# Both 16-head attentions: three bf16 parts per operand against fp32r rows in lanes of 32

## What was changed

Each head has one lane of 32 partitions: three blocks of 8 features (queries high, low, high; keys high, high, low, both as fp32r) and two rows for the negated maximum in two terms (ones on the keys' side). Four lanes fill the 128 partitions, so a score matmul contracts over 32 rows. In the causal attention the projection writes the rows where they are used, with no trip through HBM; groups 1 to 3 are projected inside the attention stage, while the first group's maxima are taken. The encoder still stores its rows and loads them back, for other reasons of layout. The first pass does keys 0 to 511 of two lanes into two adjacent banks, with one reduction over both, and the rest of the keys one lane at a time. The negated maxima are transposed and added to the query rows by VectorE. The causal mask is a matmul in both passes, and GpSimd's clearing is gone; the matmuls of zeros are gone in the causal attention and are one per item in the encoder.

```diff
-        self.q_slot = [phase.sb(f"q_slot{s}", [128, LANES, NC], BF16) for s in range(self.slots)]
-        self.k_slot = [phase.sb(f"k_slot{s}", [128, lanes.per_group, L], BF16) for s in range(self.slots)]
+        self.q_slot = [phase.sb(f"q_slot{g}", [128, NC], F32R) for g in range(lanes.groups)]
+        self.k_slot = [phase.sb(f"k_slot{g}", [128, L], F32R) for g in range(lanes.groups)]
...
+    def cut(self, act, acc, m, g, part, high, cut_done):
+        kind = self.early["row_kind"]
+        act.activation(part, acc, ACT.Identity, bias=self.kind_bias[:, 0, m, g:g + 1],
+                       scale=kind[:, m, 0:1]).then_inc(cut_done, 1)
+        act.activation(high, acc, ACT.Identity, bias=self.kind_bias[:, 1, m, g:g + 1],
+                       scale=kind[:, m, 1:2]).then_inc(cut_done, 1)
...
 def causal_qkv(nc, tag, sbuf, h, early, narrow):
-            cut_parts(dve, None, dve, cuts, 0, acc, rest, acc_done, left, cut, len(items))
+            for i, (m, at) in enumerate(items):
+                into = narrow.k_slot[0] if m else narrow.q_slot[0]
+                dve.wait_ge(cut_done, 2 * i + 2)
+                dve.tensor_tensor(into[:, at:at + NC], part[i][:], high[i][:].bitcast(F32), ALU.subtract
+                                  ).then_inc(rows_done, 1)
...
 def narrow_attention(...):
-        for lanes_at in (((3, 0, 1, 2),) if causal else ((0, 1), (2, 3))):
-            for qt in range(Q_TILES):
-                keys = q_at + (qt + 1) * 128 if causal else L
-                firsts += [("max", g, qt, lane, k0, min(NC, keys - k0)) for k0 in range(0, keys, NC)
-                           for lane in lanes_at]
+    tiles = [(g, m, at) for g in range(1, groups) for m, at in ((1, 0), (1, NC), (0, 0))] if causal else []
+        for qt in range(Q_TILES):
+            for pair in range(2):
+                firsts.append(("max", g, qt, 2 * pair, 2, NC))
+                firsts += [("max", g, qt, 2 * pair + e, 1, keys(qt) - NC) for e in range(2)]
...
-        lead = min(turn_at[0] + 18, NF)
+    lead = firsts.index(("turn", 0)) + 1
...
-        bank = [p.ps(f"bank{s}") for s in range(BANKS)]
+        ring = p.ps("ring", [128, RING, NC])
...
+            for k, (g, m, at) in enumerate(tiles):                      # on GpSimd
+                into = k_slot[g] if m else q_slot[g]
+                pool.wait_ge(cut_done, 2 * k + 2)
+                pool.tensor_tensor(into[:, at:at + NC], part[k % CUTS][:], high[k % CUTS], ALU.subtract
+                                   ).then_inc(rows_done, 1)
...
-                mm = pe.matmul(into[:, 0:width], q_slot[s][0:PRODUCTS, lane, chunk(qt, 128)],
-                               k_slot[s][0:PRODUCTS, lanes.head(lane), k0:k0 + width],
-                               start=True, stop=not diagonal)
+                for e in range(both):
+                    at, into = lane_rows(lane + e), ring[:, banks_of[m].start + e, :]
+                    mm = pe.matmul(into[:, 0:width], q_slot[g][at, chunk(qt, 128)], k_slot[g][at, k0:k0 + width],
+                                   start=True, stop=not diagonal)
...
-                for a in range(2):
-                    lane = 2 * pair + a
-                    mm = pe.matmul(e_bank[pair][:, a, 0:width], k_slot[s][0:ROWS, lanes.head(lane), chunk(kt, 128)],
-                                   q_slot[s][0:ROWS, lane, lo:], start=True, stop=True)
+                for e in range(2):
+                    at = lane_rows(2 * pair + e)
+                    mm = pe.matmul(e_bank[pair][:, e, 0:width], k_slot[g][at, chunk(kt, 128)], q_slot[g][at, lo:],
+                                   start=True, stop=not diagonal)
+                if diagonal:
+                    for e in range(2):
+                        mm = pe.matmul(e_bank[pair][:, e, 0:128], ident_bf[:], narrow.mask[:, 1, :], start=False,
+                                       stop=True)
...
-                    dve.tensor_copy(max_rows[s][:], from_bank[0:PARTS * 16, 0:128]).then_inc(taken, 1)
+                    dve.tensor_tensor(q_slot[g][:], from_bank[:, 0:NC], q_slot[g][:].bitcast(F32), ALU.add
+                                      ).then_inc(taken, 1)
...
-                    dve.tensor_reduce(maxima[:, k0 // NC, col:col + 1], from_bank[:, 0:width], AX,
-                                      ALU.max).then_inc(taken, 1)
+                    dve.tensor_reduce(maxima[:, s, at:at + both, 2 - both], ring[:, banks_of[m], 0:width],
+                                      AX, ALU.max).then_inc(taken, 1)
```

More of the change, by code:

```diff
@@ L1157, in head @@
     def head(self, lane):
-        return lane * self.per_group // LANES
+        return lane % self.per_group
 class Narrow:
[L1170 to L1173, removed]
-        self.q_slot = [phase.sb(f"q_slot{s}", [128, LANES, NC], BF16) for s in range(self.slots)]
-        self.k_slot = [phase.sb(f"k_slot{s}", [128, lanes.per_group, L], BF16) for s in range(self.slots)]
-        self.v_aug = phase.sb("v_aug", [128, lanes.heads, K_TILES, 32])
[L1177 to L1187, removed]
@@ new lines, in __init__ @@
+    def __init__(self, phase, dram, lanes, early):
+        self.dram, self.lanes, self.early = dram, lanes, early
+        self.q_slot = [phase.sb(f"q_slot{g}", [128, NC], F32R) for g in range(lanes.groups)]
+        self.k_slot = [phase.sb(f"k_slot{g}", [128, L], F32R) for g in range(lanes.groups)]
+        self.v_aug = phase.sb("v_aug", [128, lanes.heads, K_TILES, 32])
+        self.neg_wide = phase.sb("neg_wide", [128, Q_TILES, LANES, LANE])
+        self.kind_bias = phase.sb("kind_bias", [128, 2, 2, LANES])
+        self.ident_bf = phase.sb("ident_bf", [128, 128], BF16)
+        self.set = phase.sem("slots_set")
+        self.signed = phase.sem("signed")
+        if lanes.causal:
+            self.mask = phase.sb("mask", [128, 2, 128], BF16)
+        self.stored = [phase.sem(f"{m}_rows_stored") for m in "qk"]
+        self.keys_loaded = [phase.sem(f"keys_loaded{g}") for g in range(lanes.groups)]
+        self.queries_loaded = [phase.sem(f"queries_loaded{g}") for g in range(lanes.groups)]
@@ L1225, in load_keys @@
[L1225 to L1306, removed]
@@ new lines, in sign @@
+    def sign(self, pool, bias):
+        for kind in range(2):
+            for m in range(2):
+                pool.tensor_tensor(self.kind_bias[:, kind, m, :], bias[:, m, :],
+                                   self.early["row_kind"][:, m, kind:kind + 1].to_broadcast([128, LANES]),
+                                   ALU.mult).then_inc(self.signed, 1)
+        pool.tensor_copy(self.ident_bf[:], self.early.ident[:]).then_inc(self.set, 1)
+        if self.lanes.causal:
+            pool.tensor_copy(self.mask[:], self.early["causal_masks"][:]).then_inc(self.set, 1)
@@ new lines, in store, with load_keys @@
+    def store(self, engine, m, rows, i):
+        src = rows[LANE * i:LANE * i + LANE]
+        if m == 1:
+            dst = self.dram["enc_k_rows"][:, :, chunk(i, L // LANES)].rearrange("n r q -> r n q")
+        else:
+            dst = self.dram["enc_q_rows"][i // 2, :, :, chunk(i % 2, L // LANES)].rearrange("n r q -> r n q")
+        engine.dma_start(dst, src).then_inc(self.stored[m], 16)
+    def load_keys(self, engine, group):
+        src = self.dram["enc_k_rows"][2 * group:2 * group + 2].rearrange("n r t -> (n r) t")
+        for half in range(2):
+            engine.dma_start(self.k_slot[group][64 * half:64 * half + 64, :].bitcast(F32), src
+                             ).then_inc(self.keys_loaded[group], 16)
@@ new lines, in load_queries, with wait @@
+    def load_queries(self, engine, group):
+        for half in range(2):
+            src = self.dram["enc_q_rows"][half, 2 * group:2 * group + 2].rearrange("n r q -> (n r) q")
+            engine.dma_start(self.q_slot[group][64 * half:64 * half + 64, :].bitcast(F32), src
+                             ).then_inc(self.queries_loaded[group], 16)
+    def wait(self, pe, group, rows_done):
+        if self.lanes.causal:
+            if group:
+                pe.wait_ge(rows_done, 3 * group)
+            return
+        pe.wait_ge(self.keys_loaded[group], 32)
+        pe.wait_ge(self.queries_loaded[group], 32)
@@ L1461, in _ @@
         def _(act):
-            cut_parts(None, act, act, cuts, 0, acc, rest, acc_done, left, cut, SLOTS)
-            for i in range(PARTS):
-                act.wait_ge(cut[i], 2 * QUARTER)
-            for j in range(LANES):
-                narrow.store(act, 0, parts[0], j)
+            act.wait_ge(narrow.signed, 4)
+            for i, (m, c) in enumerate(items):
+                act.wait_ge(acc_done, i + 1)
+                if i >= SLOTS:
+                    act.wait_ge(rows_done, i - SLOTS + 1)
+                narrow.cut(act, acc[i % len(acc)][:, 0:MID], m, c, part[i % SLOTS][:, 0:MID],
+                           high[i % SLOTS][:], cut_done)
             act.wait_ge(table_done, 2)
             act.activation(table[:, 0:NC], table_acc[0][:], ACT.Copy).then_inc(table_copied, 1)
```

(164 more changed lines are left out.)

315 lines of the change are left out of this document (122 added, 193 removed).

## The program it belongs to

```python
def _L0_attn_ref(x, W_attn, b_attn, W_proj, b_proj):      # H, Hd = 16, 8
    q, k, v = jnp.split(x @ W_attn + b_attn, 3, axis=-1)  # each to (B, H, L, Hd)
    scores = jnp.einsum('bhqd,bhkd->bhqk', q, k) / jnp.sqrt(jnp.float32(Hd))
    scores = jnp.where(causal[None, None], scores, -jnp.inf)
    probs = jax.nn.softmax(scores, axis=-1)
    return jnp.einsum('bhqk,bhkd->bhqd', probs, v)... @ W_proj + b_proj

def _encoder_block(x, Wq, bq, Wk, bk, Wv, bv, Wo, bo, rel_bias, W1, b1, W2, b2):
    q, k, v = x @ Wq.T + bq, x @ Wk.T + bk, x @ Wv.T + bv
    qm = q.reshape(d_batch * NB_HEADS, q_len, d_head)     # no transpose: a "head" is 64
    km, vm = ...                                          # tokens x 16 pieces of 8 features
    att = jax.nn.softmax(jnp.einsum('nqd,nkd->nqk', qm, km), axis=-1)
    att_out = jnp.einsum('nqk,nkd->nqd', att + batch_pos, vm).reshape(...) @ Wo.T + bo
    att_block = layer_normalize(att_out + x)
    ff = (att_block @ W1.T + b1) @ W2.T + b2
    return layer_normalize(ff + att_block)

x = x + 0.5 * _L0_ffn_ref(...); x = x + _L0_attn_ref(_layernorm(x), ...)
x = x + 0.5 * _L0_ffn_ref(...); x = x + 0.5 * _L1_ffn_ref(...)
x = x + _L1_attn_ref(...);      x = x + 0.5 * _L1_ffn_ref(...)
```

## Where the time went without the edit

| | |
|---|---|
| time, median of 3 runs | 859.65 us (857.68 to 868.7) |
| the profiled execution's own time | 858.37 us |
| its span on the slowest core (all cores: 838.6 to 856.7) | 856.7 us |
| PE (TensorE) busy, share of the span | 697.4 us, 81% |
| DVE (VectorE) busy | 531.3 us, 62% |
| ACT (ScalarE) busy | 355.0 us, 41% |
| POOL (GpSimd) busy | 210.8 us, 25% |
| a1x, first to last matmul of the attention (from the timeline) | about 154 to 284 us |
| b1x, the same | about 581 to 690 us |

### Its profile

The page is one execution under the profiler, slowest core; times in us unless marked ns, Lnnn a source line. Parts: engine busy times, 40 slices in busy tenths (PEclk is TensorE's granted clock), DMA queues, the critical chain, the costliest instruction groups (busy, mean ns, idle before and its releaser), DMA issues. The chain is left out here.

```text
span 856.7 us, 11425 instructions; the slowest of 8 cores (838.6 to 856.7 us)
## 1 busy us (share of the span) xinstructions
PE 697.4 (81%) x3619; PEld 446.0 (52%) x3619; DVE 531.3 (62%) x1182; ACT 355.0 (41%) x737; POOL 210.8 (25%) x261
## 2 busy tenths in 40 slices
PE   8799983789999789883797799638899977768788
PEld 6577761333333477671444799412244365634787
DVE  2499964777750149675992588357986123657277
ACT  3255543025447235412473355250155722246265
POOL 2265512001101014168900364100100000600033
PEclk7899996678878789977799899877999976779899
DMA  3423014110100011224400365423320001310054
GB/s 86 138 87 110 1 25 104 40 43 15 30 2 1 1 56 57 76 88 121 124 15 1 94 129 112 111 45 72 64 48 1 16 3 35 92 39 1 3 120 85
DMA packets 39411, 49.05 MB, mean 57 GB/s; under 512 B 13487, under 2 KB 30063, under 8 KB 38967
## 3 DMA queue, kind: packets, MB, share of 16 engines
q1 hardware_dynamic: 38257, 47.14, 21.6%
q10 hardware_dynamic: 1094, 1.18, 0.5%
HBM read 44.28 MB, written 2.45 MB: 55 GB/s over the span
## 5 line engine op out<-in xcount | busy, mean ns | idle before, releaser
L1874 DVE TENSOR_REDUCE a1x_maxima<-a1x_bank 128x1 f32<-128x512 f32 (+3 forms) x128 | 68.8, 585 | 31.5 <-PE a1x_bank L1724 20.4
L1910 ACT ACTIVATE a1x_probs<-a1x_e_bank 128x1024 f32<-128x1024 f32 (+3 forms) x64 | 52.2, 866 | 78.6 <-PE a1x_e_bank L1796 78.5
L1874 DVE TENSOR_REDUCE b1x_maxima<-b1x_bank 128x1 f32<-128x512 f32 x96 | 59.9, 684 | 18.2 <-PE b1x_bank L1724 17.9
L1910 ACT ACTIVATE b1x_probs<-b1x_e_bank 128x1024 f32<-128x1024 f32 x48 | 46.5, 1024 | 48.5 <-PE b1x_e_bank L1796 48.4
L1724 PE MATMUL a1x_bank<-a1a_k_slot,a1a_q_slot 72*128 72x512 bf16 (+3 forms) x128 | 48.5, 404 | 1.0 <-DVE a1x_maxima L1874 1.0
L1686 POOL TENSOR_SCALAR_AFFINE_SELECT a1x_probs<-a1x_probs 128x256 f32<-128x256 f32 x32 | 12.9, 406 | 119.5 <-ACT a1x_probs L1910 119.2
L683 ACT ACTIVATE f1e_high<-f1e_hidden 128x512 fp32r<-128x512 f32 x36 | 22.8, 634 | 36.7 <-DVE f1e_hidden L703 36.6
L1796 PE MATMUL a1x_e_bank<-a1a_q_slot,a1a_k_slot 75*128 75x512 bf16 (+3 forms) x128 | 36.8, 392 | 0.8 <-ACT a1x_probs L1910 0.8
L1724 PE MATMUL b1x_bank<-b1a_k_slot,b1a_q_slot 72*128 72x512 bf16 x96 | 37.1, 400 | 0.0
L1722 PE MATMUL b1x_bank<-zero_bf 128*128 128x512 bf16 x52 | 22.1, 425 | 17.5 <-DMA b1a_q_slot<-scratch_enc_q_parts 17.2
L1810 PE MATMUL a1x_o_bank<-a1x_probs,a1a_v_aug 128*32 128x512 f32 (+3 forms) x256 | 34.7, 619 | 0.8 <-POOL a1x_probs L1686 0.8
(11 more groups left out here) (596 smaller groups left out, 1913.3 us busy)
## 6 DMA issues: line engine op xcount, KB each, us to landing
g_w_raw<-in_win_experts SPq DMA_DIRECT2D x32, 192.0 KB, 2.4
g1e_share<-scratch_combine SPq DMA_DIRECT2D x32, 192.0 KB, 4.0
f1e_share<-scratch_combine SPq DMA_DIRECT2D x9, 512.0 KB, 4.1
g2e_share<-scratch_combine SPq DMA_DIRECT2D x32, 128.0 KB, 3.3
f_w_raw<-in_moe_w SPq DMA_DIRECT2D x9, 384.0 KB, 3.3
a1a_k_slot<-scratch_causal_k_parts SPq DMA_DIRECT2D x12, 192.0 KB
f2e_share<-scratch_combine SPq DMA_DIRECT2D x9, 256.0 KB, 3.2
b1x_window<-scratch_bias_table SPq DMA_DIRECT2D x6, 320.0 KB, 5.9
```

The source lines that it names most:

```text
L1874: dve.tensor_reduce(maxima[:, k0 // NC, col:col + 1], from_bank[:, 0:width], AX, ALU.max).then_inc(taken, 1)
L1910: act.activation(probs[u % 2][:, 2 * pair:2 * pair + 2, 0:width], e_bank[pair][:, :, 0:width], ACT.Exp, scale=scale).then_inc(exp_done, 1)
```

## Timing with the edit

The kernel now needs 12.4% more time.

| | before | after |
|---|---|---|
| time, median | 861.25 us (4 runs) | 967.34 us (4 runs) |
| ratio of the times, 95% interval | | 1.124 (1.118 to 1.130): slower |
| the profiled execution's own time / its span | 858.37 / 856.7 us | 966.25 / 964.5 us |
| PE / DVE / ACT busy | 697.4 / 531.3 / 355.0 us | 792.1 / 523.4 / 365.8 us |
| mean granted clock of the cores | 0.863 to 0.894 | 0.755 to 0.773 |

The spans differ by 107.8 us, and the stage limits account for all of it: the causal attention starts 11.8 us earlier and takes 63.9 us longer, the encoder attention takes 56.6 us longer, and what lies between them and behind them is within 1 us.

A forecast was written before the change was run, and what follows sets the result against it. TensorE was taken to bound the stretches with both passes, VectorE after the change. Causal 10 + 8 + 10 = 28 us, encoder 4 and some 8 to 10, total about 41, less 5 kept back: 823 us, between 800 and 846.

The forecast's parts named there:

- TensorE's work per unit: Causal attention, both passes: second pass halves, 18 us saved; paired half of first pass some 7 more; mask matmuls take back about 5.
- The causal attention after its lead: Causal stretch behind the first maxima: 98 us become some 88, with VectorE bounding and the last eight units following ScalarE.
- the encoder's, put at 8 to 10 us less: Encoder attention: its 109 us lose some 8 to 10 by the causal scaling, with its maxima, 59.9 us, staying as a floor.
- Sooner start of the causal attention: Before the causal attention: no 12.8 us TensorE wait for query parts from HBM, so it starts about 10 us sooner.
- The 4 us forecast for the encoder's shorter chain of cuts: Encoder's query and key parts: the round trip through HBM stays but with fewer cuts, saving 4 us.
- The shorter lead: Causal stretch before the first exponential: only one group's maxima ahead, so 32 us shrink to some 24, less three groups' projections.
- coupling of pairs to three banks: Ring of three banks: 5 us kept back from the total saving of about 41 us.
- Two lanes at once halve the second pass: Causal second pass: 36.8 us for 128 matmuls halves if two lanes on different array rows run together, 18 us saved.
- VectorE's floor: Causal attention: maxima hardly shrink; three groups' maxima plus normalizing about 62 us, with ring waits about 70; VectorE then bounds.
- The other side: Whole kernel: paired matmuls do not overlap, thinner stream drops TensorE's clock from 0.81 to 0.5; about 885 us; slower 0.06.

## Afterwards

### Why the prediction was wrong

**Main cause.** The change replaces score matmuls over 72 and 75 rows by matmuls over 32, and TensorE's granted clock fell, where both passes run, from 0.81 (causal, on the slowest core; 0.97 to 1.00 on six others) and 1.00 (encoder) to 0.5, that is 1.2 GHz, in both attentions. With nothing but the rows of the score matmuls cut to 24 and 27, the kernel before fell to a clock of 0.50 while TensorE was busy 86.00 of 86.00 us of the encoder's two passes, and took 1018 us (one run) in place of 863. With nothing but the rows raised to 128 (the lanes' scores summed), the kernel after rose to a clock of 0.92 to 0.94 and took 901 us in place of 967. The step that failed is the third of the forecast, TensorE's work per unit: it was priced from durations taken at the old clock, and the clock was left to stand. The causal attention after its lead, put at 88 us in place of 98, took 157 (175.7 to 333.0 us), and the encoder's, put at 8 to 10 us less, took 56.6 more.

**Sooner start of the causal attention.** Forecast 10 us, for the trip through HBM that goes; measured 11.8. Right. The 4 us forecast for the encoder's shorter chain of cuts did not show: from the end of the one attention to the first score matmul of the other it took 300.4 us before and 299.6 after.

**The shorter lead.** The lead, the stretch of maxima before the first exponential, was to shrink from 32 to 24 us; it took 33.3 (142.4 us to the first second-pass matmul at 175.7). VectorE's work in it fell from 27.87 us to 20, but it waited for TensorE. With scores over 128 rows the second pass began at 176.9 us when the first pass reduced two banks at once (pairs), and at 172.3 us when it took one bank at a time. The prediction held back only 5 us for all coupling of pairs to three banks. Over the whole kernel, with 128 rows and the higher clock, undoing the pairs took the ratio to the kernel before from 1.048 to 1.015, some 28 us. With the 32 rows of the change and the low clock, undoing them left it where it was: 962 us, ratio 1.126 against 1.124.

**Two lanes at once halve the second pass.** The overlap came: two matmuls of 512 columns over 32 rows took 0.79 us together, against 1.06 us for two (bf16) over 27 rows of the same strip, at the same clock. The halving did not: the causal second pass kept TensorE busy 36.8 us before and 37.0 after, since the lower clock took what the overlap gave. The Trainium skill's page "TensorE: Matmul & The Clock Gate", under "Why this matters for your kernels", says that a matmul over 32 rows takes as long as one over 128 and that the gain lies in running several at once. The traces agree: at the low clock one of 512 columns took 0.79 us over 32 rows and 0.80 over 128, and two over 32 rows together 0.79. In Part 1, "The HAM clock gate", the same page of the Trainium skill ties the clock to how busy the engine has been. With score matmuls over 24 and 27 rows the clock was 0.50 with TensorE busy 86.00 of 86.00 us, so a busy engine is not enough, and the measurement decides.

**VectorE's floor.** That its causal maxima would hardly shrink was right (69.1 against 68.8 us). That VectorE would then bound the stage was wrong: before those reductions it stood 80.7 us for TensorE, against 31.5 before the change.

**The other side.** The prediction named one way to a slower kernel: pairs that do not overlap, and a thinner stream of matmuls that drops the clock to 0.5. It priced that at 885 us, with 6 in 100 for slower. The clock did fall to 0.5, so that number was met, but by luck: with the rows cut and the stream as dense as before it fell as well. The pairs did overlap, and the outcome was priced far too low. Matmuls that the change does not touch slowed too: the causal value products went from 34.7 to 48.5 us busy. The two attentions together grew from 233.0 to 353.5 us, by 120.5.

**What stays open.** No height between 32 and 72 rows was tried, so where the clock starts to fall is not known, and whether it goes by the rows themselves or by the alternation of narrow matmuls with others over 128 rows is not separated. Matmuls of zeros over the full array between the 32-row ones raised the clock in part (on core 5 a mean of 0.79 from 180 to 360 us of the causal attention, on core 7 0.50 over 81 and 155 us) and took more time than they gave, 1073 us; how much full-height work it takes, and whether zeros count as real values would, is open. With 128 rows and single banks, the kernel was still 1.5% slower than the one before. That may be the fp32r stationary loads (189 ns against 108) or the added mask matmuls, but neither was tried alone. The parts do not add up to the whole either: raising the rows to 128 also takes the overlap away, so the 66 us that it gave back are the net of the two.

### What to carry to other kernels

A matmul over few rows takes as long as one over all 128 (0.79 against 0.80 us at the same clock), and a stream made mostly of such matmuls cost the whole engine half its clock here; two lanes at once then only bought back what the clock took, and all other matmuls paid. Before splitting a contraction into lanes, look at the granted clock of the stage and ask how much of the array the new stream fills, not only how busy it is. One reduction over two banks of a ring of three saves a few instructions and can take away the overlap of the two engines (undoing it gave back some 28 us at the high clock, nothing at the low one): keep such a ring at one bank an item.

### What the runs showed of the hardware that was not expected

- A TensorE that is busy without a gap can stay at 1.2 GHz: 86.00 of 86.00 us with score matmuls over 24 and 27 rows, beside value matmuls over 128, at 0.50. The same order over 72 and 75 rows ran at 1.00 in the encoder's attention, and at 0.81 on two cores and 0.97 to 1.00 on six in the causal one.
- A matmul of zeros over the full array ahead of every first-pass item and every pair brought the clock back only in part, and not alike on all cores: 0.50 in 81 and 155 us of the two attentions on core 7, with the engine busy 99% and 97%; 1.00 from 210 to 230 us on core 5. The kernel took 1072.76 us.
- Two 32-row matmuls on different rows of the array, into different banks, overlap wholly: 0.79 us for two, and 0.79 for one alone at the same clock. Two pairs that started 0.01 us apart took 0.79 us each.
